# Gathered destination nodes of a graph layer: 40 groups of 26 with four chunks of edges each, in place of 85 groups of 12 with two

## The edit

Fat nodes become 40 groups of 26 (1040 nodes) with four chunks each, so 160 chunks a layer in place of 170, and bunches of 8 groups in place of 17. The thin nodes fall from 2105 to 2085, the thin groups from 421 to 417, and the last thin block from 305 to 285 columns. The ring keeps eight buffers: two groups in place of four. The selector tile grows from 170 x 12 to 160 x 26 elements a partition; it and the ring move into a part of SBUF that is reused later.

```diff
-    PER, FAT = 5, 12
-    FATS = 85
-    BUNCH = 17
+    PER, FAT, CH = 5, 26, 4
+    FATS = 40
+    BUNCH = 8
...
-    SLOTS = GROUPS + 2 * FATS
+    SLOTS = GROUPS + CH * FATS
...
-        fatS = sb("fatS", [P, 2 * FATS, FAT])
-        msgs = sb("msgs", [P, MR, D])
-        idx = sb("idx", [P, 2 * FATS], I32)
+        idx = sb("idx", [P, CH * FATS], I32)
...
             A = [gnn.enter_context(nc.sbuf_tensor(f"A{i}", [P, TILES * WMAX], F32)) for i in range(2)]
+            fatS = gnn.enter_context(nc.sbuf_tensor("fatS", [P, CH * FATS, FAT], F32))
+            msgs = gnn.enter_context(nc.sbuf_tensor("msgs", [P, MR, D], F32))
...
-                for c in range(2 * FATS):
+                for c in range(CH * FATS):
                     r = c % MR
-                    if c % 2 == 0 and (l or c >= MR):
-                        pool.wait_ge(fat_used, l * FATS + (c - MR) // 2 + 1)
+                    if c % CH == 0 and (l or c >= MR):
+                        pool.wait_ge(fat_used, l * FATS + (c - MR) // CH + 1)
...
-                for k in range(2):
-                    c = 2 * g + k
-                    pe.wait_ge(got[c % MR], 16 * (l * len(range(c % MR, 2 * FATS, MR)) + c // MR + 1))
+                for c in range(CH * g, CH * g + CH):
+                    pe.wait_ge(got[c % MR], 16 * (l * len(range(c % MR, CH * FATS, MR)) + c // MR + 1))
                 for fo in range(H):
-                    for k in range(2):
-                        c = 2 * g + k
+                    for k in range(CH):
+                        c = CH * g + k
                         mm = nc.tensor.matmul(bank[EDGE_BANK][:, (fo * BUNCH + j) * FAT:(fo * BUNCH + j + 1) * FAT],
-                                              msgs[:, c % MR, fo * P:(fo + 1) * P], fatS[:, c, :], start=(k == 0), stop=(k == 1))
+                                              msgs[:, c % MR, fo * P:(fo + 1) * P], fatS[:, c, :], start=(k == 0), stop=(k == CH - 1))
                 mm.then_inc(fat_used, 1)
...
-                n = 2 * FATS
+                n = CH * FATS
```

More of the change, by code:

```diff
@@ L57, in gnn_moe_program @@
     LCOLS = -(-FULL // P)
-    assert THIN % PER == 0 and FATS % BUNCH == 0 and 2 * BUNCH * FAT <= 512 and QUAD * MC <= 512 and FULL > (LCOLS - 1) * P and E - FULL * P < P and E > 2 * P
+    assert THIN % PER == 0 and FATS % BUNCH == 0 and H * BUNCH * FAT <= 512 and MR % CH == 0 and QUAD * MC <= 512 and FULL > (LCOLS - 1) * P and E - FULL * P < P and E > (CH + 1) * P
     QB = [6, 14, 14, 14, 14, 14, 14]
@@ L512, in _ @@
             nc.gpsimd.iota(bound_i[:, 0:GROUPS], [[PER, GROUPS]], base=0, channel_multiplier=0).then_inc(consts, 1)
-            nc.gpsimd.iota(bound_i[:, GROUPS:SLOTS], [[FAT, FATS], [0, 2]], base=THIN, channel_multiplier=0).then_inc(consts, 1)
+            nc.gpsimd.iota(bound_i[:, GROUPS:SLOTS], [[FAT, FATS], [0, CH]], base=THIN, channel_multiplier=0).then_inc(consts, 1)
             nc.gpsimd.iota(bound_i[:, SLOTS:W128], [[0, W128 - SLOTS]], base=N, channel_multiplier=0).then_inc(consts, 1)
@@ L587, in over_rows @@
                     pool.dma_start(to[P - 1:P, 0:E - cut], of[cut:E].rearrange("(a c) -> a c", a=1)).then_inc(over_in, 16)
-                for k, n in ((PREV, P), (PREV2, 2 * P)):
+                for k, n in ((PREV, P), (PREV2, CH * P)):
                     to = over[:, k, :].bitcast(I32)
-                    pool.dma_start(to[0:1, n:FC], dst[0:FC - n].rearrange("(a c) -> a c", a=1)).then_inc(over_in, 16)
-                    pool.dma_start(to[1:P - 1, :], dst[FC - n:cut - n].rearrange("(p c) -> p c", c=FC)).then_inc(over_in, 16)
+                    r0, c0 = divmod(n, FC)
+                    pool.dma_start(to[r0:r0 + 1, c0:FC], dst[0:FC - c0].rearrange("(a c) -> a c", a=1)).then_inc(over_in, 16)
+                    pool.dma_start(to[r0 + 1:P - 1, :], dst[(r0 + 1) * FC - n:cut - n].rearrange("(p c) -> p c", c=FC)).then_inc(over_in, 16)
                     pool.dma_start(to[P - 1:P, 0:E - cut], dst[cut - n:E - n].rearrange("(a c) -> a c", a=1)).then_inc(over_in, 16)
@@ L1233, in _ @@
             nc.vector.tensor_scalar(fat[:, :], col[:, :], float(GROUPS), None, ALU.is_ge)
-            then(nc.vector.tensor_scalar(tmp_c[:, :], col[:, :], GROUPS + 0.5, 0.5, ALU.subtract, ALU.mult))
+            then(nc.vector.tensor_scalar(tmp_c[:, :], col[:, :], GROUPS + (CH - 1) / 2.0, 1.0 / CH, ALU.subtract, ALU.mult))
             then(nc.vector.tensor_scalar(tmp_c[:, :], tmp_c[:, :], ROUND, ROUND, ALU.add, ALU.subtract))
@@ L1238, in _ @@
             nc.vector.tensor_scalar(keystep[:, :], fat[:, :], -float(PER), float(PER), ALU.mult, ALU.add)
-            then(nc.vector.scalar_tensor_tensor(out=half[:, :], in0=tmp_c[:, :], scalar=-2.0, in1=col[:, :], op0=ALU.mult, op1=ALU.add))
+            then(nc.vector.scalar_tensor_tensor(out=half[:, :], in0=tmp_c[:, :], scalar=-float(CH), in1=col[:, :], op0=ALU.mult, op1=ALU.add))
             nc.vector.tensor_scalar(gnode[:, :], tmp_c[:, :], float(FAT), float(THIN), ALU.mult, ALU.add)
```

## The computation

```python
def _hconv(x, src, dst, ew, w1, b1, w2, b2, g, b):
    h = jax.nn.relu(x @ w1 + b1)
    msg = ew[:, None] * h[src]
    agg = jax.ops.segment_sum(msg, dst, num_segments=x.shape[0])
    h = agg @ w2 + b2
    return jax.nn.relu(_bn(h, g, b))

h = _hconv(x, src, dst, hyperedge_weight, c1_w1, c1_b1, ...)
h = jax.nn.relu(_bn(h, bn1_g, bn1_b))
h = _hconv(h, src, dst, hyperedge_weight, c2_w1, c2_b1, ...)
h = _bn(h, bn2_g, bn2_b)
return jax.nn.relu(h + residual)
```

## The kernel as it stood

| | before |
|---|---|
| median of 3 runs | 1089.23 us (1089.08 to 1094.13) |
| profiled execution: time, span | 1089.07 us, 1086.9 us |
| busy PE, DVE, ACT, POOL | 941.7, 481.7, 317.8, 432.0 us |
| granted TensorE clock, mean | 0.939 |

### One profiled run, no edit

One profiled execution on the slowest core, in us unless ns is written; L12 is line 12 of the kernel. 1 busy time (PEld: TensorE's weight loads), 2 busy tenths in 40 slices (PEclk: granted clock), 3 DMA queues, 4 the chain that ended last, 5 costly groups with the idle time before them and its releaser, 6 DMA issues.

```text
span 1086.9 us, 14552 instructions
## 1 busy us (share of the span) xinstructions
PE 941.7 (87%) x5599; PEld 808.8 (74%) x5599; DVE 481.7 (44%) x1211; ACT 317.8 (29%) x574; POOL 432.0 (40%) x454
## 2 busy tenths in 40 slices
PE   3897999999999999379999999999537149999994
PEld 3567988988999987237788888889523049999993
DVE  4577754645646530502000000000397417788783
ACT  1632212121222220561000000000365137666770
POOL 2503644444454444000566666666200712222323
PEclk9998999999999999689999999999659669999997
DMA  5136546264462636001676666533322562456410
GB/s 166 42 134 234 185 128 238 62 243 164 134 238 65 235 109 211 2 19 58 195 269 194 196 195 200 168 113 95 134 82 70 173 213 91 133 166 206 166 44 7
DMA packets 65937, 156.93 MB, mean 144 GB/s; under 512 B 10055, under 2 KB 41230, under 8 KB 64588
## 3 DMA queue, kind: packets, MB, share of 16 engines
q1 hardware_dynamic: 44300, 100.64, 26.4%
q0 software_dynamic: 20496, 54.30, 16.7%
q10 hardware_dynamic: 1072, 1.05, 0.3%
HBM read 99.16 MB, written 59.17 MB: 146 GB/s over the span
## 4 chain that ended last, share of the span: by engine, by line
PE 81%; DVE 7%; ACT 5%; issue 2%; DMA 2%; POOL 2%; POOLq 0%; SPq 0%; ACTq 0%; DVEq 0%
PE bank L718 33%; PE bank L748 12%; PE bank L694 9%; PE bank L912 8%; PE bank L897 8%; PE bank L681 4%; PE bank L667 4%; ACT X L1049 2%; DMA msgs<-hidden_rows,idx 1%; ACT X L1051 1%; POOL msgs L569 1%; POOL expert_rows L612 1%; DVE X L1393 1%; DVE st L1139 1%; PE bank L757 1%
## 5 line engine op out<-in xcount | busy, mean ns | idle before, releaser
L569 POOL DMA_INDIRECT msgs<-hidden_rows,idx x340 | 329.4, 969 | 353.6 <-PE bank L748 193.5
L718 PE MATMUL bank<-A,rows 128*128 128x280 f32 (+2 forms) x1600 | 412.8, 397 | 6.0 <-issue 5.5
L718 PEld LDWEIGHTS bank<-A,rows 128*128 128x128 f32 x1600 | 277.2, 193 | 54.3 <-issue 5.6
L748 PEld LDWEIGHTS bank<-fatS,msgs 128*128 128x128 f32 x1360 | 178.2, 193 | 17.6 <-issue 3.2
L1344 DVE BATCH_NORM_STATS2 bst<-X 128x6 f32<-128x280 f32 (+3 forms) x104 | 40.6, 407 | 302.8 <-ACT X L970 151.1
L748 PE MATMUL bank<-fatS,msgs 128*128 128x12 f32 x1360 | 164.4, 250 | 1.7 <-DMA msgs<-hidden_rows,idx 1.7
L960 ACT COPY A<-bank 128x500 f32<-128x500 f32 x106 | 60.9, 575 | 248.8 <-PE bank L694 248.8
L1221 DVE TENSOR_TENSOR work<-iota_f,work 128x512 f32<-128x512 f32 x106 | 73.3, 692 | 122.7 <-PE bank L694 121.0
L1223 DVE TENSOR_SCALAR work<-iota_f,work 128x125 f32<-128x125 f32 x421 | 116.4, 348 | 0.0
L694 PE MATMUL bank<-work 128*128 128x125 f32 x842 | 114.1, 279 | 0.0
L694 PEld LDWEIGHTS bank<-work 128*128 128x128 f32 x842 | 108.4, 193 | 6.0
(11 more groups left out here) (187 smaller groups left out, 1038.9 us busy)
## 6 DMA issues: line engine op xcount, KB each, us to landing
adj<-A SPq DMA_DIRECT2D x6, 3500.0 KB, 12.2
A<-adj SPq DMA_DIRECT2D x25, 700.0 KB, 4.3
work<-in_L_ffn_w SPq DMA_DIRECT2D x16, 1024.0 KB, 8.6
expert_rows<-fill SPq DMA_DIRECT2D x32, 257.0 KB
msgs<-hidden_rows,idx POOLq DMA_INDIRECT x340, 3.0
hidden_rows<-rows SPq DMA_DIRECT2D x6, 768.0 KB, 4.4
rows<-expert_rows SPq DMA_DIRECT2D x8, 516.0 KB, 3.9
rows<-expert_rows SPq DMA_DIRECT2D x8, 512.0 KB, 6.2
```

The costliest lines, as they stand in the source:

```text
L569: nc.gpsimd.indirect_dma_start(out=msgs[:, r, :], out_offset=None, in_=hw_dram, in_offset=bass.IndirectOffsetOnAxis(ap=idx[:, c:c + 1], ax ...
L718: mm = nc.tensor.matmul(bank[2 * (m % 2) + fo][:, 0:w], rows[:, hi, fo * P:(fo + 1) * P], A[b % 2][:, hi * w:(hi + 1) * w], start=(hi == 0 ...
L748: mm = nc.tensor.matmul(bank[EDGE_BANK][:, (fo * BUNCH + j) * FAT:(fo * BUNCH + j + 1) * FAT], msgs[:, c % MR, fo * P:(fo + 1) * P], fatS[ ...
```

## Expected

The prediction took TensorE to bound the chain almost throughout from 90 to 777 us. It summed -10 us saved, +4.7 us for selectors and +2 us for the ring to about -4 us: 1085 us, range 1077 to 1094.

## Measured

Run time stayed within half a per cent, up by 0.46%.

The changed kernel takes 1098.17 us (median of 8 runs, 1093.88 to 1102.0), the kernel before 1092.72 us (8 runs, 1089.08 to 1096.49): ratio 1.0046, 95% interval 1.0026 to 1.0066. It is slower, by about 5 us, clear of the noise but within 2%, which still counts as the same time. The profiled executions lie further apart, 9.4 us (1098.43 and 1089.07 us), as the one of before is as fast as the fastest of its runs.

What follows compares the result with a forecast made beforehand.

Steps and rivals of the forecast that it cites:

- the class "same": Whole kernel: the outcome that its time stays the same, chance 0.48, beside faster 0.38 and slower 0.14.
- the term for the coarser ring and the narrow last block: Gather ring: two groups deep, bubbles and longer waits, against 2.5 us saved in layer two's last block; +2 us net.
- the warning: Near 402 us: a gather landing of 10.6 us on the chain, whose wait grows with four gathers per group.
- Stalls in the wide blocks: Wide blocks: if the two-group ring stalls there too, 0.15 us on each of 80 groups costs 12 us, giving 1097 us.
- TensorE's saving: TensorE products: fewer fat records, a narrower last thin block and fewer thin groups, together about -10 us.
- the wider stream: Fat products at line 748: 26 columns in place of 12 give back about 2 us of the 8 us saved.
- The narrower last block: Last thin block: 20 columns fewer save 0.017 us on each of 200 instructions, 3.3 us.
- the four thin groups: Thin products: four groups fewer remove 8 instructions, saving 0.9 us.
- The selectors: Two selector operations on the chain: growing from 2040 to 4160 elements per partition adds 4.7 us.

## Looking back

### Why the prediction was wrong

The forecast was 1085 us (1077 to 1094) against 1089.23 us, a gain of 4 us. Measured were 1098.17 us against 1092.72 us, a ratio of 1.0046 (1.0026 to 1.0066): a loss, above the range. It is small enough for the class "same", which had the highest chance (0.48).

**The main cause.** Eight gather buffers hold only two of the new groups, and TensorE starts a group when all four of its gathers have landed. In layer one, whole adjacency stores of 3500 KB keep the core's 16 DMA engines busy (91 to 96% from 131 to 143 us), and the gathers that TensorE then waited for landed after 9.5 to 12.0 us, where the median is 3.0 us. The last gather of a group starts 11.3 us (median) before TensorE has come to that group (its lead); before the change it was 13.6 us, so most late landings stayed hidden. TensorE waited four times, 9.4 us in all (0.9 us before), and after three of the waits its clock was low (granted clock 0.53, 0.81 and 0.69 in the stretches behind them, so partly at 1.2 in place of 2.4 GHz), which cost another 8.5 us. With the stores cut in five pieces, each sent when the products reach it, the changed kernel took 1077.86 us, with 16 buffers and whole stores 1076.02 us; both took 19 us off layer one and left no wait for a gather in it. The same pieces in the kernel before took 1.3 us off its layer one. The kernel before, made to wait, multiply and refill by pairs of its narrow groups, took 1127.59 us, with 16.1 us of such waits in layer one. So the loss needs both the late landing and the coarse refill of a short ring. Whether the store itself or the four fill transfers of 257 KB behind it make the gathers late stays open.

**The step that failed** is the term for the coarser ring and the narrow last block, put at +2 us net. It priced 2.5 us saved by two gathers fewer at the end of layer two, where GpSimd sets the pace; there the net came to about nothing, as layer two gained 6.1 us and the products alone account for 6.3 us. The same short ring meets the stores of layer one, and there it cost 8.5 us of added waits and 8.5 us of low clock. The forecast had seen the warning, a gather that landed after 10.63 us and stood on the chain, and said that this wait would grow; but it gave the growth no price of its own and took it for one place. In the trace of before that gather started 9.9 us ahead of its group, so TensorE waited 0.9 us. Four gathers take 2.5 us longer to issue than two (two times 1.25 us), and the refill begins only when the whole group has been used; the lead fell by 2.3 us in the median.

**Stalls in the wide blocks** were named as the way to a slower result, at 0.15 us on each of 80 groups. The place was right and the form wrong: 36 of the 40 groups of layer one don't wait at all, and four waits of up to 4.1 us make the sum. The low clock behind a wait was in no term.

**TensorE's saving, put at 10 us, is about 13.5 us.** The forecast took 0.10 us for each of the 80 records saved and gave back 2 us for the wider stream, which no run shows. A record of the fat product costs 0.113 us at either width: after the change 16 records and the two changes of line around them take 1.70 us plus 0.10 us (18 adjacency records take 4.33 and 20 take 4.80 us, so 0.235 us each leaves 0.10 us a group); before, 8 records take 0.79 us plus 0.11 us (8 adjacency records take 1.99, 10 take 2.46 us). 80 records fewer are 9.0 us. The narrower last block gives 1.8 us a layer (ten records there took 2.50 us in place of 2.68 us, and a layer has 100 of them), and the four thin groups give 0.9 us. That 26 columns cost what 12 do was right: 16 records at 12 columns, run in one piece, took 1.70 us too. The Trainium skill, TensorE: Matmul & The Clock Gate, section LDWEIGHTS, gives the time of a weight load in ns as its number of columns divided by 1.2, however many rows it has. By that, 107 ns for 128 columns is an estimate of a record's time, and the 113 ns measured lie 6 ns above it. The records of the weight loads themselves last 192 ns in the median, so they overlap.

**The selectors, put at +4.7 us, cost about 4 us.** Their two operations take 8.90 us after and 4.48 us before, 4.4 us more. TensorE's idle time ahead of the first adjacency product grew from 5.5 to 9.3 us, so 3.8 us reached the path. With the two operations done twice in the kernel before, the first product came 4.0 us later and the ratio was 1.0051 (1.0031 to 1.0072).

**The addition** has a slip too: -10 + 4.7 + 2 is -3.3, not "about -4". It changes the forecast by less than 1 us.

**The sum again, for the profiled executions:** layer one +3.8 (selectors) + 8.5 (waits) + 8.5 (low clock) - 4.5 (fat products) - 1.8 (narrower last block) - 0.9 (thin groups) = +13.6 us, measured +14.7; layer two -4.5 - 1.8 = -6.3 us, measured -6.1. Some 1 us of layer one and 1.2 us of the span outside both layers stay unassigned. Without the waits and the low clock the same terms give 352.2 - 0.9 + 3.8 - 4.5 - 1.8 - 0.9 = 347.9 us for layer one, and with the stores in paced pieces it took 347.6 us.

### What to carry to other kernels

A ring must be counted in units of what the consumer waits for, and its lead in us compared with the longest landing in the trace, not the median: the kernel before had landings of up to 11.4 us beside a median of 3.0 us, and with the lead cut from 13.6 to 11.3 us in the median one wait of 0.9 us became four of 9.4 us together. When a change makes units coarser, look in every stage for large transfers that share the DMA engines with the ring; cutting those transfers into paced pieces, or adding buffers, took 19 us off layer one here. A wait of TensorE of a few us can cost about twice its length: after three of the four waits the work behind ran at 1.2 GHz, 8.5 us lost beside the 9.4 us of waiting.

### What the runs showed of the hardware that was not expected

- A gather of 128 rows that lands after 3.0 us in the median took up to 12.7 us in the changed kernel, where whole stores of 3500 KB go out on another queue, and up to 6.4 us where the same stores were cut into paced pieces of 700 KB (7.4 us with such pieces in the kernel before). The Trainium skill, DMA: Bandwidth & Descriptors, section Queues, rings and completion order, says that every DMA engine goes round its queues packet by packet, and that the semaphore increment of a transfer lands only after all earlier writes of that engine, of other queues too. The late landings contradict neither; no run here separates the two.
- TensorE, busy for 2.26 of 6.00 us from 137 to 143 us, ran on at a granted clock of 0.53 over the next 6 us, and 16 records took 3.58 us in place of 1.70 us.
- The moving width of a small fp32 product is free between 12 and 26 columns: 16 records took 1.70 us at either.
